# Adding expert biases through the weights, forming nine products on TensorE, and moving one buffer

**Profiler page.** One profiled execution on the slowest core, in us unless ns is written; L12 is line 12 of the kernel. 1 busy time (PEld: TensorE's weight loads), 2 busy tenths in 40 slices (PEclk: granted clock), 3 DMA queues, 4 the chain that ended last, 5 costly groups with the idle time before them and its releaser, 6 DMA issues. The chain is left out here.

```text
span 235.1 us, 3662 instructions; the slowest of 8 cores (232.4 to 235.1 us)
## 1 busy us (share of the span) xinstructions
PE 197.4 (84%) x1246; PEld 131.1 (56%) x1246; DVE 176.8 (75%) x409; ACT 115.5 (49%) x217; POOL 93.9 (40%) x138
## 2 busy tenths in 40 slices
PE   7998999774765897989899997799898995998981
PEld 7985776231221453433467465647687994964650
DVE  2256999999999979999888767559999392276442
ACT  8134899990597515632053442578722215224240
POOL 7137347754444445556185522211398000002111
PEclk9999999999557599999999999999999999799998
DMA  4899593420202100300000000000021120000000
GB/s 91 228 280 271 153 234 69 143 106 0 89 0 89 53 36 1 89 0 0 3 0 0 0 4 0 1 3 0 6 25 17 21 23 9 3 0 1 3 22 22
DMA packets 18861, 12.32 MB, mean 52 GB/s; under 512 B 11926, under 2 KB 17562, under 8 KB 18842
## 3 DMA queue, kind: packets, MB, share of 16 engines
q1 hardware_dynamic: 18842, 12.08, 19.1%
HBM read 11.25 MB, written 0.29 MB: 49 GB/s over the span
## 5 line engine op out<-in xcount | busy, mean ns | idle before, releaser
L936 POOL TENSOR_TENSOR shared_region<-shared_region,m_c_sb 128x512 f32<-128x512 f32 x31 | 39.3, 1267 | 19.0 <-DVE shared_region L1384 17.4
L1062 PE MATMUL m_yps<-shared_region,ident 128*128 128x512 f32 x64 | 38.7, 692 | 3.9 <-DVE m_g L1394 3.5
L1234 ACT ACTIVATE shared_region<-m_delta,m_a_neg 128x256 f32<-128x256 f32 x64 | 27.5, 497 | 9.4 <-DVE shared_region L1384 6.9
L1062 PEld LDWEIGHTS m_yps<-shared_region,ident 128*128 128x128 f32 x64 | 13.9, 222 | 8.8 <-issue 5.0
L676 DVE SCALAR_TENSOR_TENSOR f_acc<-f_s,f_gate,f_acc 128x256 f32<-128x256 f32 x30 | 15.0, 500 | 2.5 <-ACT f_s L545 1.5
L545 ACT ACTIVATE f_s<-m_front,scale_back 128x512 f32<-128x512 f32 x12 | 8.3, 688 | 17.0 <-PE m_front L496 17.0
L1384 DVE TENSOR_TENSOR_SCAN shared_region<-shared_region,m_carry,m_Bps 128x256 f32<-128x256 f32 x22 | 15.8, 740 | 0.9
L1052 PE MATMUL m_Bps<-m_bc,m_sel 96*128 96x512 bf16 x22 | 9.4, 437 | 7.7 <-DVE shared_region L1384 7.7
L1373 DVE TENSOR_TENSOR m_Bps<-m_u,m_Bps 128x512 f32<-128x512 f32 x22 | 14.9, 676 | 0.0
L1384 DVE TENSOR_TENSOR_SCAN shared_region<-shared_region,m_Bps 128x256 f32<-128x256 f32 x22 | 14.1, 673 | 0.8
L493 PE MATMUL m_front<-f_parts,f_zh 128*128 128x512 f16 x48 | 14.3, 379 | 0.0
(11 more groups left out here) (405 smaller groups left out, 507.0 us busy)
## 6 DMA issues: line engine op xcount, KB each, us to landing
m_c_sb<-m_c_rows SPq DMA_DIRECT2D x8, 512.0 KB, 3.9
split_whole<-in_L_ffn_expert_w SPq DMA_DIRECT2D x8, 256.0 KB, 6.8
s_w_in<-in_L_attn_b_W_in SPq DMA_DIRECT2D x2, 656.0 KB, 8.4
m_w_conv<-in_L_attn_a_conv_w SPq DMA_DIRECT2D x1, 1024.0 KB, 9.9
x_res<-in_L_attn_a_x SPq DMA_DIRECT2D x2, 256.0 KB, 6.6
m_w_in<-in_L_attn_a_in_proj_w SPq DMA_DIRECT2D x2, 256.0 KB, 5.4
s_w_out<-in_L_attn_b_W_out SPq DMA_DIRECT2D x1, 512.0 KB, 10.6
shared_region<-s_y SPq DMA_DIRECT2D x32, 16.0 KB, 1.9
```

What stands on the lines that cost most here:

```text
L936: nc.gpsimd.tensor_tensor(hc[:, step % NHC], hs[:, step % NHS], bc_mid(c_sb[:, quad % 2, n % NCQ, :], KD), ALU.mult).then_inc(s_hc, 1)
L1062: nc.tensor.matmul(yps[:].rearrange("p k t -> p (k t)"), ident[:], hc[:, step % NHC].rearrange("p k t -> p (k t)"), start=(n == 0), stop=( ...
L1234: ins = nc.scalar.activation(dA[:, step % NDA, m, :], delta[:, h, m, :], ACT.Exp, scale=a_neg[:, m, n:n + 1])
```

**Timings so far.**

| what | value |
|---|---|
| median of 3 runs | 236.69 us (236.12 to 243.58) |
| the profiled execution's own time | 236.91 us |
| its span on the slowest core | 235.1 us (all cores 232.4 to 235.1) |
| PE busy | 197.4 us, 84% |
| DVE busy | 176.8 us, 75% |
| ACT busy | 115.5 us, 49% |
| POOL busy | 93.9 us, 40% |
| granted TensorE clock, mean by core | 0.944 to 0.963 |

**Task.**

```python
# stage 1: state n = 0..15, decay exp(delta*A), input (delta*xc)*B
deltaA = jnp.exp(delta[..., None] * A)
BX = (delta * xc)[..., None] * Bm[:, :, None, :]
_, hs = jax.lax.associative_scan(_scan_combine, (deltaA, BX), axis=1)
y = jnp.einsum('blhn,bln->blh', hs, Cm) + D * xc
...
# stages 2 and 4: x is the layernormed residual
logits = jnp.einsum('bsd,de->bse', x, router_w) + router_b
h = jnp.einsum('td,edf->etf', xf, expert_w) + expert_b[:, None, :]
expert_out = jax.nn.silu(h)
combined = jnp.einsum('etf,te->tf', expert_out, full_w.reshape(-1, E)).reshape(B, S, D)
out = jnp.einsum('bsd,df->bsf', combined, proj_w) + proj_b
...
# stage 3: the x that enters a chunk, weighed, then Y_diag inside the chunk
Y_diag = jnp.einsum('bclhn,bcshn,bchls,bcshp->bclhp', Ch, Bh, Lm, xd)
```

**Modification.** (a) The layernormed input sums to zero over its 256 features. So the biases of experts and router are folded: half of (row 0 + row 128 - bias) is subtracted from every weight row, and 1 is added to features 0 and 128 of z while it is copied out of PSUM. The expert shift is built at the start (rows loaded, split in three bf16 parts on DVE, spread by 8 matmuls on PE, copied by 4 ACT instructions, subtracted by POOL in 4 instructions of 128x1024); the bias matmul of every unit and of the router goes. Only the projection's bias keeps its matmul. (b) For nine scan steps (`BY_PE`) the product u times B is a matmul of the turned u with a diagonal of B's column; ACT makes the diagonals, and copies the turned B and u. DVE skips its multiplication in those steps. (c) Tile 1's weighed x moves from `y2` to `rest`, and ACT's `square` no longer waits for the DMAs that read it. (d) The order of small pieces changes: A_log and D are loaded earlier, ACT forms a_neg, one weight part moves from the second half's steps on ACT into step 11 of the first, the first output projection is a step earlier.

```diff
+    def load(self, act):
+        w, E = self.weights.w, self.E
+        act.dma_start(self.rows[0:KD * E], w["expert_w"].rearrange("e (k p) n -> p (e k) n", p=P)[0]).then_inc(self.s_rows, 16)
+        act.dma_start(self.rows[KD * E:], w["expert_b"]).then_inc(self.s_rows, 16)
...
+    def spread_selector(self, act, sem):
+        self.nc.scalar.activation(self.selector[:], bc_last(self.columns[:, 0], P), ACT.Copy, scale=0.5).then_inc(sem, 1)
...
+    def split_rows(self, dve, chain):
+        nc, rows, rest, parts = self.nc, self.rows, self.rest, self.row_parts
+        n = 3 * self.E
+        dve.wait_ge(self.s_rows, 32)
+        chain.link(nc.vector.tensor_copy(parts[0:n], rows))
+        chain.link(nc.vector.tensor_tensor(rest, rows, parts[0:n], ALU.subtract))
+        chain.link(nc.vector.tensor_copy(parts[32:32 + n], rest))
+        nc.vector.tensor_tensor(parts[64:64 + n], rest, parts[32:32 + n], ALU.subtract).then_inc(self.s_rows, 1)
...
+    def spread(self, pe, e, bank):
+        if e == 0:
+            pe.wait_ge(self.s_rows, 33)
+        at = e % self.weights.EB * D
+        return self.nc.tensor.matmul(bank[:, at:at + D], self.selector[:, e, :], self.row_parts[:], start=True, stop=True)
...
+    def take(self, act, j, bank):
+        self.nc.scalar.activation(self.shift[:, j], bank, ACT.Copy).then_inc(self.s_taken, 1)
...
+    def subtract(self, pool, j, whole):
+        pool.wait_ge(self.s_taken, self.NJ)
+        pool.wait_ge(self.weights.whole[j // 2], 16 * 2 * KD)
+        own = whole[:, j].rearrange("p k e n -> p k (e n)")
+        self.nc.gpsimd.tensor_tensor(own, own, bc_mid(self.shift[:, j], KD), ALU.subtract).then_inc(self.s_shifted, 1)
...
     def square(self, act, j):
-        act.wait_ge(self.weights.whole[j // 2], 16 * 2 * KD)
+        act.wait_ge(self.shift.s_shifted, j + 1)
...
             for z_part, w_part in ((self.zh, 0), (self.zh, 1), (self.zl, 0)):
-                nc.tensor.matmul(hps, z_part[:, q, k, :], self.weights.parts[:, j, w_part, k, :],
-                                 start=(k == 0 and z_part is self.zh and w_part == 0), stop=False)
-        cols = slice(self.EB * D * j, self.EB * D * (j + 1))
-        nc.tensor.matmul(hps, self.scale.bias_up[:], self.bias.parts[:, cols], start=False, stop=True).then_inc(self.s_h, 1)
+                mm = nc.tensor.matmul(hps, z_part[:, q, k, :], self.weights.parts[:, j, w_part, k, :],
+                                      start=(k == 0 and z_part is self.zh and w_part == 0),
+                                      stop=(k == KD - 1 and z_part is self.zl))
+        mm.then_inc(self.s_h, 1)
...
+            act.wait_ge(self.s_const, 9)
+        nc.scalar.activation(self.zh[:, at], self.turned[:, at], ACT.Identity, scale=self.scale.Z_UP, bias=self.first_up[:])
+        nc.scalar.activation(self.zT[:, at], self.turned[:, at], ACT.Identity, bias=self.ident[:, 0:1]).then_inc(self.s_zT, n)
...
+    BY_PE = (8, 10, 12, 13, 14, 15, NS + 3, NS + 5, NS + 7)
...
+        u_turned = (g[:].rearrange("p k t -> p (k t)"), y2[:].rearrange("p k t -> p (k t)"))
+        b_diag = hT[:].rearrange("p i (k t) -> p i k t", k=TB)
...
+        order = [(0, HT), (0, XC), (SH, 0), (SH, 1), (SH, 2), (SH, 3), (0, CV), (1, HT), (0, DBC), (0, DT), (1, XC), (0, Z),
+                 (0, BT), (1, CV), (0, UT), (1, Z), (1, DBC), (1, BT), (1, DT), (1, UT)]
...
             column(dt_b, w["dt_proj_b"], s_wd)
+            rows(a_log, w["A_log"], s_wa)
+            column(d_skip, w["D"], s_wa)
             sp.dma_start(w_in[:, :, D:], halves[:, :, D:]).then_inc(split.s_ssd, 16)
             split.load_ssd(sp)
-            rows(a_log, w["A_log"], s_wa)
-            column(d_skip, w["D"], s_wa)
             sp.dma_start(keep[:], keep_dram.partition_broadcast(P)).then_inc(s_keep, 16)
...
             bias.take_parts(pool)
+            pool.wait_ge(s_bc3, 1)
+            for j in range(split.NJ):
+                shift.subtract(pool, j, split.whole)
+            pool.wait_ge(shift.s_shifted, split.NJ)
             for n in range(NS):
                 read_out(0, n)
-                if n == 5:
+                if n == 6:
                     split.take_root(pool)
+                if n == 12:
...
+            def turn_b(h):
+                pe.wait_ge(s_dlow, h + 1)
+                if h == 0:
+                    pe.wait_ge(s_bc3, 1)
+                else:
+                    pe.wait_ge(s_sz, 1)
+                for t in range(TB):
+                    mm = nc.tensor.matmul(bank_of(h, BT)[:, 2 * NS * t:2 * NS * (t + 1)], dlow[R:R + 2 * NS, t * P:(t + 1) * P],
+                                          ident[R:R + 2 * NS, R:R + 2 * NS], start=(t == 0), stop=(t == TB - 1),
+                                          skip_group_check=True)
...
+            def turn_u(h):
+                pe.wait_ge(s_u, h + 1)
+                pe.wait_ge(s_inj, operand(B_TURNED, h))
+                for t in range(TB):
+                    for k in range(KD):
+                        mm = nc.tensor.transpose(bank_of(h, UT)[:, t * D + k * P:t * D + (k + 1) * P],
+                                                 u[:, h, k, t * P:(t + 1) * P], ident[:])
+                mm.then_inc(s_full, 1)
...
+            def inject(step):
+                h, n = divmod(step, NS)
+                wait_if(pe, s_scan, step - len(bx) + 1)
+                pe.wait_ge(s_inj, operand(DIAGONAL, step))
+                bank = bx[step % len(bx)]
+                for t in range(TB):
+                    for k in range(KD):
+                        mm = nc.tensor.matmul(bank[:, k, t * P:(t + 1) * P], u_turned[h][:, t * D + k * P:t * D + (k + 1) * P],
+                                              b_diag[:, BY_PE.index(step) % 2, t, :], start=(t == 0 and k == 0),
+                                              stop=(t == TB - 1 and k == KD - 1), skip_group_check=True)
+                mm.then_inc(s_B, 1)
             def accumulate(step):
...
                 if step > 0 and step + 2 < 2 * NS:
-                    broadcast_B(step + 2)
+                    if step + 2 in BY_PE:
+                        inject(step + 2)
+                    else:
+                        broadcast_B(step + 2)
                 if step >= 2:
...
+            def spread_shift():
+                pe.wait_ge(s_sel, 1)
+                for e in range(shift.E):
+                    mm = shift.spread(pe, e, shift_bank(e // ffn.EB))
+                    if e % ffn.EB == ffn.EB - 1:
+                        mm.then_inc(s_full, 1)
...
+            spread_shift()
             convs(0, 0, 8)
             transposes(1)
             x_proj(0)
             dt_proj(0)
+            pe.wait_ge(shift.s_taken, split.NJ)
             in_proj(1, XC, 0, 0)
             in_proj(1, XC, 0, 1)
             in_proj(0, Z, KD, 0)
...
             broadcast_B(2)
+            turn_b(0)
             convs(1, 0, 3)
-            front_pieces = {0: lambda: convs(1, 3, 5), 1: lambda: convs(1, 5, 7), 2: lambda: convs(1, 7, 8),
-                            3: lambda: (in_proj(1, Z, KD, 0), in_proj(1, Z, KD, 1)), 4: lambda: add_up(),
-                            6: lambda: x_proj(1), 8: lambda: dt_proj(1), 10: lambda: accumulate_skip(0)}
+            front_pieces = {0: lambda: convs(1, 3, 5), 1: lambda: convs(1, 5, 7), 2: lambda: (convs(1, 7, 8), turn_u(0)),
+                            3: lambda: (in_proj(1, Z, KD, 0), in_proj(1, Z, KD, 1)), 5: lambda: add_up(),
+                            6: lambda: x_proj(1), 8: lambda: (turn_b(1), dt_proj(1)), 10: lambda: accumulate_skip(0),
+                            15: lambda: turn_u(1)}
             for n in range(NS):
                 step_of_scan(0, n)
...
-            ffn_pieces = {3: lambda: out_proj(0), 5: lambda: accumulate_skip(1), 6: lambda: (pe.wait_ge(split.s_step, 4), turn_pair(0)),
-                          8: lambda: (pe.wait_ge(bias.placed, 96), ffn.router(pe, 0, 2)),
+            ffn_pieces = {2: lambda: out_proj(0), 5: lambda: accumulate_skip(1), 6: lambda: (pe.wait_ge(split.s_step, 4), turn_pair(0)),
+                          8: lambda: ffn.router(pe, 0, 2),
                           9: lambda: experts(0, 0), 10: lambda: experts(0, 1), 12: lambda: experts(0, 2),
                           13: lambda: experts(0, 3), 14: lambda: experts(1, 0)}
...
+            def take_b(h):
+                act.wait_ge(s_full, full(h, BT))
+                nc.scalar.activation(b_turned[:, h], bank_of(h, BT)[:, 0:TB * 2 * NS].rearrange("p (t n) -> p t n", t=TB),
+                                     ACT.Copy).then_inc(s_inj, 1)
+            def take_u(h):
+                act.wait_ge(s_full, full(h, UT))
+                nc.scalar.activation(u_turned[h], bank_of(h, UT), ACT.Copy).then_inc(s_inj, 1)
+            def diagonal(step):
+                h, n = divmod(step, NS)
+                at = BY_PE.index(step)
+                act.wait_ge(s_inj, operand(B_TURNED, h))
+                if at >= 2:
+                    act.wait_ge(s_B, BY_PE[at - 2] + 1)
```

(84 more changed lines are left out.)

145 lines of the change are left out of this document (85 added, 60 removed).

**Outcome.** Run time went down by 1.2%.

The changed kernel takes 234.07 us (median of 20 runs, 232.36 to 236.98) against 236.97 us of the kernel before (20 runs, 235.30 to 245.82). The ratio is 0.9882, 95% interval 0.9860 to 0.9904: 2.9 us less by the medians and 2.8 us by the ratio, about a third of the 8.3 us forecast. The gain stays under 2%, and the time lies outside the range of 224.0 to 232.2 us. In some executions the cores of one die show a lower granted clock and take some per cent longer; the ratios leave those executions out.

What follows compares the result with a forecast made beforehand. DVE was taken to set the scan stage's pace. Gains of 3.0 (scan stage), 2.1 and 0.7 (feed-forward blocks) and 2.5 (buffer) sum to 8.3 us off 236.7; forecast 228.2 us, 8 in 10 between 224.0 and 232.2.

Steps and rivals of the forecast that it cites:

- the front and the scans together: Up to the last scan: fewer DVE products, less ACT's late step sizes and POOL's subtractions, leave about 3 us gain.
- POOL's four subtractions of 128x1024: Ahead of POOL's first read-out: the subtractions that shift the weights were to cost about 0.5 us.
- Nine products less on DVE: Scan stage: nine products u times B leave DVE, 676 ns each, 6.1 us at most, not all coming through.
- ACT's late step sizes: Scan stage: ACT, already full from 32 to 52 us, gets more work, so step sizes come about 2.5 us late.
- The bias matmul: Feed-forward blocks: each holds PE 0.22 us; removal gains 2.1 us in the first block, 0.7 us in the second.
- The buffer move: Third stage: tile 0's square no longer waits for DMAs reading its output buffer, PE's idle gap goes, about 2.5 us.
- The clock as the open point: PE, 62 to 72 us, granted 0.50: spread matmuls may keep full clock, giving a microsecond or two more.
- The named way to no gain: Scan steps 12 to 15: half clock makes PE the limit, with late ACT; scan gain and about 3 us more lost, 234 us.

**Why the prediction was wrong.**

The forecast was 228.2 us, between 224.0 and 232.2, from a sum of 8.3 us (which off 236.7 us is 228.4 us); measured were 234.07 us, 2.9 us less (ratio 0.9882, 0.9860 to 0.9904). The direction was right, the size and the range were not.

The main cause: DVE and POOL hold each other up in operations that read SBUF, and the two large parts of the change add such meetings. They took 3.2 us ahead of the first scan and, on the core where it was added up, 4.1 us in the scans. With the buffer move alone the kernel before took 233.75 us (ratio 0.9879, 0.9835 to 0.9922), the same as with the whole change. All the rest, nine products less on DVE and the folded biases, comes to about nothing.

As means over the cores, the front and the scans together were to gain 3.0 us and lost 0.2 us. The first feed-forward block was to gain 2.1 us and gained 0.4 us, the second was to gain 0.7 us and gained 0.5 us. The buffer was to bring 2.5 us and brought 2.6 us. The part of the third stage ahead of it lost 0.4 us, mostly on one core.

- **The failed step: "POOL's four subtractions of 128x1024 stand ahead of its first read-out and cost about 0.5 us".** They cost 3.2 us. They were priced as a delay of POOL, which had room. But they run while DVE makes the step sizes and u, the last two operations ahead of its first product and scan, both from SBUF to SBUF: 0.69 and 0.75 us became 1.91 and 2.74 us. With the subtractions left out these were 0.69 and 0.75 us again and the first scan started at 30.1 instead of 33.3 us. With similar POOL work put into the kernel before, it started 2.3 us later and the kernel took 1.8 us more.

  The time of the slowest core gets less of it back: with the subtractions left out the changed kernel took 232.72 us (ratio to before 0.9833, 0.9783 to 0.9883), 1.4 us less. On the slowest core of its profiled execution DVE then waited 2.3 us for PE early in the scans, where the granted clock was 0.79.
- **Nine products less on DVE, at most 6.1 us, of which ACT's late step sizes were to take 2.5 us, so 3.6 us left.** Net it is 2.7 us (scans of 79.9 us with all products on DVE, 77.2 us in the changed kernel). That this is near was luck, as the loss has another cause. In the scans of the changed kernel DVE waits for no step size: it is busy 9.5 to 10 of 10 us. Its product, with an operand in PSUM, had run while POOL read out the scan before. Without it, DVE goes from the scan straight into operations that have their operands in SBUF, and meets POOL's read-out, which the same scan has released. Of the four weight parts two take 2.06 us and one 1.87 us instead of 1.26 us, the second step size takes 1.71 instead of 0.93 us. On one core products fell by 6.8 us (0.76 us each from start to start, where 0.68 us was counted) and other operations grew by 4.1 us. With POOL's read-out cut to 32 columns the weight parts took 1.26 us, the step size 0.67 us and the scans 71.4 us.
- **The bias matmul, 2.1 us in the first feed-forward block and 0.7 us in the second.** Taken out of the kernel before, it brings 1.2 and 0.7 us. In the first block DVE sets a point that the prediction did not have: the matmuls that need DVE's rest of z start 13.9 us after the last scan with the bias matmul and without it, so the three bias matmuls ahead of it bring nothing, and PE waits 0.67 us there. In the changed kernel the gains are 0.8 us on six cores and 0.5 us. The other two cores took 33.5 us for the first block, with a granted clock of 0.83 over 10 us of it, where the kernel before had 1.00. As a mean 0.4 us of gain are left. ACT's copies of the turned z with a bias take 0.68 instead of 0.59 us. They do not explain the difference to 1.2 us: with the same copies and all products back on DVE the block took 31.7 us, as in the kernel before without the bias matmul (31.6 us).
- **The buffer move, 2.5 us.** Right: 2.6 us between the combinations of tiles 0 and 1, as the square no longer waits for the DMAs and PE fills its gap.
- **The clock as the open point.** It was higher where it had been low: 0.70 to 1.00 by core from 62 to 72 us, where the kernel before had 0.50 to 0.66. The mean by core rose from 0.944 to 0.963 before to 0.963 to 0.984. No run shows time gained by it in the scans. The only wait of DVE for PE in the scans of the kernel before, 0.42 to 1.23 us on five cores, is for the first output projection. It is gone with all products on DVE too, also on a core with the same granted clock there (0.67), so the new order removed it. The named way to no gain, a half clock with PE as limit of the last steps of the first half, did not occur. PE became the limit elsewhere, on one core and early in the scans, only with the subtractions left out.

**What to carry to other kernels.**

A move of work onto an idle POOL, or work put where DVE runs from SBUF to SBUF, is to be priced by what DVE does at that moment, not by POOL's free time. Look at both timelines side by side, and let POOL's work fall beside DVE instructions with a PSUM operand; for the subtractions this was not tried. Before a DVE instruction is taken away, ask what ran in its shadow on POOL and what of DVE will stand there instead. In these traces the wait stood in DVE's durations (2.06 instead of 1.26 us) and in no idle time, so compare the durations of equal instructions. A term that rests on a buffer wait with a visible gap on both sides (here 5.18 us on ACT, 2.58 us on PE) was the safest, and worth trying alone.

**What the runs showed of the hardware.**

DVE and POOL hold each other up, and only in some kinds of instructions. DVE's tensor with tensor from SBUF (0.69 us alone) took up to 1.91 us beside POOL, its weight part 2.06 instead of 1.26 us. The scan with its input in PSUM (0.67 us for 256 columns) and the product with a PSUM operand (0.68 us) keep their times while POOL runs. It also goes the other way: POOL's 128x8 addition took 1.19 us when it came in the middle of a weight part, and 0.20 us in the variant where it came ahead of it. DVE's copies to bf16 (0.28 alone, 0.68 us) and its one-input 128x512 operation (0.43 alone, 0.96 us) were held too.

The Trainium skill, "SBUF — State Buffer", section "SBUF: two separate sides", says of the port pair that DVE and GpSimd share: "whichever of {DVE op in a 2-port perf mode, or with two SBUF inputs (only against a GpSimd op that reads SBUF); GpSimd op} starts first gets the pair for the whole instruction; the other fully blocks." This case's traces agree to within 0.2 us. POOL's first two subtractions ended at 28.96 and 31.73 us on one core, and the two DVE operations that came into them ended at 29.50 and 32.28 us, 0.54 and 0.55 us later; alone they take 0.69 and 0.75 us. The weight part of 2.06 us ended 1.08 us after POOL's read-out; alone it takes 1.26 us. So each of the three ran nearly its whole length behind the end of POOL's instruction.

What is left open: a place for the subtractions where they meet no such DVE instruction was not tried. Nor is it known why the first feed-forward block takes 32.0 us on most cores of the changed kernel and 31.7 us with all products back on DVE. On one core PE's matmuls stand at the same distances in both (within 0.04 us over 20 us), and it is DVE's addition of a tile that starts 0.3 us later. Why the clock fell to 0.83 on two cores of the changed kernel in this block is open as well.
